# Two half passes for the routing choice, and a new order of expert steps, in a twelve-stage transformer kernel

## What was changed

All of it lies in `capacity_experts_ffn`.

- `choose` works on one half of the tiles at a time (`WT` = 16): `choose(0)` needs the logits of batches 0 to 3 alone, `choose(1)` those of 4 to 7. The logits of the two halves lie in two PSUM banks. The exponential is split too: on ACT `exp(0)` stands behind `normalise(5)`, `exp(1)` behind `normalise(7)`.
- SP stores `rows` in two halves. POOL's gathers wait for both.
- On PE, `turn(0)` moves ahead of `find_slots(3)`, `turn(1)` ahead of `upward(0)`, and `downward(0)` behind `find_slots(4)`, `turn(2)` and `upward(1)`. ACT's copies follow.
- On DVE, `mark(4)` moves behind `read_slots(3)`; in the loop over the experts `mark(e + 4)` stands where `mark(e + 5)` stood, and `weigh(e)` goes ahead of `read_slots(e + 4)`.

```diff
     W = D + KINDS
     NX = 4
+    HALVES = NT // WT
+    HB = B // HALVES
     with ExitStack() as ctx:
         sb = lambda n, shape, dt=F32: ctx.enter_context(nc.sbuf_tensor(f"{tag}_{n}", shape, dt))
...
         logits, probs, mask = (sb(n, [P, NT, KINDS]) for n in ("logits", "probs", "mask"))
         m, r, noop = sb("m", [P, NT]), sb("r", [P, NT]), sb("noop", [P, NT])
-        top = sb("top", [P, NT])
+        top = sb("top", [P, WT])
...
         tile_no, token_no, quarter_no, empty_row = (sb(n, [P, w]) for n, w in (
...
         turned_ps = [xT_ps[:], out_ps[:].rearrange("p q d -> p (q d)")]
-        logits_ps, prefix, total = up[0], up[2], up[3]
+        logits_ps, prefix, total = up[0:HALVES], up[2], up[3]
+        half = lambda h: slice(h * WT, (h + 1) * WT)
...
         with nc.Block() as block:
...
                 sp.wait_ge(s.empty_set, 1)
                 sp.dma_start(by_tile(token_rows)[:, NT:, :], empty[:]).then_inc(s.empty_stored, 16)
-                sp.wait_ge(s.rows_ready, 1)
-                sp.wait_ge(s.xn_ready, NT)
-                sp.dma_start(by_tile(token_rows)[:, 0:NT, :], rows[:]).then_inc(s.rows_stored, 16)
+                for h in range(HALVES):
+                    sp.wait_ge(s.rows_ready, h + 1)
+                    sp.wait_ge(s.xn_ready, WT * (h + 1))
+                    sp.dma_start(by_tile(token_rows)[:, half(h), :], rows[:, half(h), :]).then_inc(s.rows_stored, 16)
                 sp.dma_start(Wi[:], inp["L0_ffn_experts_inter"].rearrange("e d i -> d e i")).then_inc(s.experts_loaded, 16)
                 sp.dma_start(Wo[:], inp["L0_ffn_experts_out"].rearrange("e (c p) d -> p e c d", p=P)
...
                     pe.wait_ge(s.xnT_ready, b + 1)
                     for t in range(TB):
-                        at = (b * TB + t) * KINDS
-                        last = pe.matmul(logits_ps[:, at:at + KINDS], xnT[:, b % 2, t * P:(t + 1) * P],
+                        at = (b % HB * TB + t) * KINDS
+                        last = pe.matmul(logits_ps[b // HB][:, at:at + KINDS], xnT[:, b % 2, t * P:(t + 1) * P],
                                          G.routerT[:], start=True, stop=True)
                     last.then_inc(s.logits_psum, 1)
...
                     if b:
                         route(b - 1)
-                pe.wait_ge(s.masked, 1)
+                pe.wait_ge(s.masked, HALVES)
                 flat = mask[:].rearrange("p t e -> p (t e)")
                 pe.matmul(prefix[:, 0:NT * KINDS], G.upto[:], flat, start=True, stop=True)
...
                 stir(pe, G, up[0][:], 2)
                 find_slots(2)
-                stir(pe, G, up[0][:], 4)
+                stir(pe, G, up[0][:], 8)
+                turn(0)
                 find_slots(3)
-                stir(pe, G, up[0][:], 4)
-                turn(0)
+                turn(1)
                 upward(0)
-                turn(1)
                 for e in range(E):
                     if e + 4 < E:
                         find_slots(e + 4)
-                    if e == 0:
-
-                        downward(0)
                     if e + 2 < E:
                         turn(e + 2)
                     if e + 1 < E:
                         upward(e + 1)
-                    if e:
-                        downward(e)
+                    downward(e)
...
             @block.vector
...
                 te = lambda ap: ap[:, 0:NT * KINDS].rearrange("p (t e) -> p t e", e=KINDS)
...
-                def choose():
-
-                    wide = [P, NT, KINDS]
-                    dve.wait_ge(s.logits_psum, B)
-
-                    dve.wait_ge(s.rstd_ready, B)
-                    do(dve.tensor_tensor(logits[:], logits_ps[:, 0:NT * KINDS].rearrange("p (t e) -> p t e", e=KINDS),
-                                         N.rstd[:].unsqueeze(2).to_broadcast(wide), ALU.mult))
-                    do(dve.tensor_tensor(logits[:], logits[:], G.router_b[:].unsqueeze(1).to_broadcast(wide), ALU.add))
-                    softmax_rows(do, dve, s.shifted, probs[:], logits[:], m[:], NT)
-                    dve.wait_ge(s.exp_ready, 1)
-                    do(dve.tensor_reduce(m[:], probs[:], AX.X, ALU.add))
-                    do(dve.reciprocal(r[:], m[:]))
-                    do(dve.tensor_tensor(probs[:], probs[:], r[:].unsqueeze(2).to_broadcast(wide), ALU.mult))
-                    T = RankTiles(rest=second[:], top=top[:], desc=G.desc[:])
-                    find_first(do, dve, T, probs[:], mask[:], NT)
-                    find_second(do, dve, T, probs[:], mask[:], NT)
-                    do(dve.tensor_scalar(logits[:], probs[:], 0.0, None, ALU.is_gt))
-                    do(dve.tensor_tensor(mask[:], mask[:], logits[:], ALU.mult))
+                def choose(h):
+
+                    at, wide = half(h), [P, WT, KINDS]
+                    dve.wait_ge(s.logits_psum, HB * (h + 1))
+
+                    dve.wait_ge(s.rstd_ready, HB * (h + 1))
+                    do(dve.tensor_tensor(logits[:, at], logits_ps[h][:, 0:WT * KINDS].rearrange("p (t e) -> p t e", e=KINDS),
+                                         N.rstd[:, at].unsqueeze(2).to_broadcast(wide), ALU.mult))
+                    do(dve.tensor_tensor(logits[:, at], logits[:, at], G.router_b[:].unsqueeze(1).to_broadcast(wide), ALU.add))
+                    softmax_rows(do, dve, s.shifted, probs[:, at], logits[:, at], m[:, at], WT)
+                    dve.wait_ge(s.exp_ready, h + 1)
+                    do(dve.tensor_reduce(m[:, at], probs[:, at], AX.X, ALU.add))
+                    do(dve.reciprocal(r[:, at], m[:, at]))
+                    do(dve.tensor_tensor(probs[:, at], probs[:, at], r[:, at].unsqueeze(2).to_broadcast(wide), ALU.mult))
+                    T = RankTiles(rest=second[:, at], top=top[:], desc=G.desc[:])
+                    find_first(do, dve, T, probs[:, at], mask[:, at], WT)
+                    find_second(do, dve, T, probs[:, at], mask[:, at], WT)
+                    do(dve.tensor_scalar(logits[:, at], probs[:, at], 0.0, None, ALU.is_gt))
+                    do(dve.tensor_tensor(mask[:, at], mask[:, at], logits[:, at], ALU.mult))
                     dve.engine_nop().then_inc(s.masked, 1)
-                    do(dve.scalar_tensor_tensor(out=rows[:, :, D:], in0=probs[:], scalar=0.5, in1=mask[:],
+                    do(dve.scalar_tensor_tensor(out=rows[:, at, D:], in0=probs[:, at], scalar=0.5, in1=mask[:, at],
                                                 op0=ALU.mult, op1=ALU.mult))
                     dve.engine_nop().then_inc(s.rows_ready, 1)
...
                     N.aggregate(dve, do, b)
                 do(dve.memset(ones_r[:], 1.0))
-                choose()
+                choose(0)
+                choose(1)
                 dve.wait_ge(s.counted, 6)
                 number()
...
                 mark(3)
                 read_slots(2)
-                mark(4)
                 read_slots(3)
                 dve.wait_ge(s.xn_ready, NT)
                 do(dve.tensor_copy(noop[:], rows[:, :, D + E]))
                 for e in range(E):
-
-                    if e + 5 < E:
-                        mark(e + 5)
+                    if e + 4 < E:
+                        mark(e + 4)
+                    weigh(e)
                     if e + 4 < E:
                         read_slots(e + 4)
-                    weigh(e)
                     if e:
                         for t in range((e - 1) * NT // (E - 1), e * NT // (E - 1)):
...
                     act.activation(xnT[:, b % 2, :], turned_ps[b % 2], ACT.Copy).then_inc(s.xnT_ready, 1)
...
-                def exp():
-                    act.wait_ge(s.shifted, 1)
-                    act.activation(probs[:], probs[:], ACT.Exp).then_inc(s.exp_ready, 1)
+                def exp(h):
+                    act.wait_ge(s.shifted, h + 1)
+                    act.activation(probs[:, half(h)], probs[:, half(h)], ACT.Exp).then_inc(s.exp_ready, 1)
...
                 for b in range(B):
...
                     if b >= 2:
                         normalise(b - 2)
+                exp(0)
                 normalise(B - 2)
-                exp()
                 normalise(B - 1)
+                exp(1)
                 def copy_xT(e):
                     act.wait_ge(s.turned, e + 1)
...
                 copy_xT(0)
+                copy_xT(1)
                 hide(0)
-                copy_xT(1)
                 for e in range(1, E):
                     if e + 1 < E:
...
                 pool.tensor_copy(place16[:], place_no[:]).then_inc(s.counted, 1)
                 pool.wait_ge(s.empty_stored, 16)
-                pool.wait_ge(s.rows_stored, 16)
+                pool.wait_ge(s.rows_stored, 16 * HALVES)
                 for e in range(NX - 1):
                     gather(e)
                 for e in range(E):
```

## What the kernel has to compute

```python
x = x + 0.5 * ffn(layernorm(x))
# ffn: router with 8 outputs, 7 experts with weights and one that does nothing
logits = x @ router_w.T + router_b
probs  = softmax(logits)
mask   = the two largest of each token
...
# each expert takes at most 512 tokens, in the order of the tokens
y_e = relu(x_rows @ inter[e]) @ out[e]      # 128 -> 512 -> 128
out[token] += probs[token, e] * y_e
# the eighth "expert" returns the token itself, weighted by its probability
```

## Where the time went without the edit

| | |
|---|---|
| runs | 2831.82, 2825.27, 2822.75 us |
| median | 2825.27 us |
| the profiled execution | 2831.82 us, its span 2830.0 us |
| mean granted clock of PE | 0.914 of full |
| busy share | PE 83%, DVE 72%, ACT 65%, POOL 33% |
| the stage's first use | about 46 to 169 us of the span |
| its second use | about 292 to 427 us |

### One profiled run, no edit

How to read it: one execution, slowest core, us unless ns; L and a number is a source line. 1 busy time by engine, 2 the same in 40 slices (tenths; PEclk the granted TensorE clock), 3 DMA queues, 4 the chain that set the end, 5 groups by cost and what they waited for, 6 DMA issues and landing times. The chain is left out here.

```text
span 2830.0 us, 44541 instructions
## 1 busy us (share of the span) xinstructions
PE 2343.2 (83%) x13383; PEld 1202.3 (42%) x13383; DVE 2039.1 (72%) x5815; ACT 1843.1 (65%) x4697; POOL 929.5 (33%) x1259
## 2 busy tenths in 40 slices
PE   3768686558888876799999999997868888888888
PEld 3545554412222244444444444445324444444453
DVE  4546637779999947576666666665688899999855
ACT  2223224347777763577777777775559999999955
POOL 2632374444534334300000000004734444444427
PEclk9878596679999986899999999999979999999989
DMA  6420412032232200000000000000011111111001
GB/s 176 122 76 1 152 47 63 9 74 50 51 81 49 53 5 2 29 1 1 1 1 1 1 1 1 1 1 1 1 39 27 31 31 31 31 31 31 1 1 30
DMA packets 227629, 94.65 MB, mean 33 GB/s; under 512 B 175746, under 2 KB 215490, under 8 KB 227394
## 3 DMA queue, kind: packets, MB, share of 16 engines
q1 hardware_dynamic: 218560, 82.61, 12.2%
q0 software_dynamic: 3584, 7.58, 1.0%
q10 hardware_dynamic: 5250, 1.62, 0.3%
HBM read 30.66 MB, written 19.17 MB: 18 GB/s over the span
## 5 line engine op out<-in xcount | busy, mean ns | idle before, releaser
L2563 ACT ACTIVATE s_pT<-s_ps_t 128x512 f32<-128x512 f32 x1024 | 625.5, 639 | 140.7 <-PE s_ps_t L2151 124.0
L2311 DVE TENSOR_REDUCE s_neg_max<-s_ps_a 128x1 f32<-128x512 f32 x1024 | 666.1, 682 | 62.7 <-PE s_ps_a L2117 52.7
L2554 ACT ACTIVATE s_first<-s_ps_a,s_neg_max 128x512 f32<-128x512 f32 x512 | 390.8, 764 | 24.0 <-DVE s_neg_max L2311 22.4
L2163 PE MATMUL s_ps_t<-ident,s_first 128*128 128x128 f32 x2048 | 317.0, 286 | 80.7 <-ACT s_pT L2563 68.4
L2895 DVE CUSTOM_DVE_ANT_0 s_e<-s_ps_a,w_alibi 128x128 f32<-128x128 f32 (+3 forms) x512 | 230.9, 488 | 187.6 <-PE s_ps_a L2740 187.4
L2482 POOL TENSOR_SCALAR s_first<-s_first,s_rec 128x512 f32<-128x512 f32 x128 | 232.1, 1814 | 365.5 <-DVE s_rec L2317 359.5
L3011 ACT ACTIVATE s_e<-s_e,s_neg_max 128x128 f32<-128x128 f32 (+3 forms) x512 | 282.9, 555 | 41.7 <-DVE s_neg_max L2895 40.3
L2117 PE MATMUL s_ps_a<-s_lanesT 64*128 64x512 bf16 x1024 | 275.8, 402 | 38.5 <-DMA s_lanesT<-n_lanes 21.7
L2163 PEld LDWEIGHTS s_ps_t<-ident,s_first 128*128 128x128 f32 x2048 | 221.6, 142 | 179.9 <-ACT s_pT L2563 137.2
L2181 PE MATMUL s_ps_o<-s_pT,n_v_pad 128*32 128x512 f32 x2048 | 278.4, 617 | 12.3 <-ACT s_oT L2569 12.3
L3021 ACT ACTIVATE s_pT<-s_ps_t 128x512 f32<-128x512 f32 (+3 forms) x512 | 195.9, 434 | 123.8 <-PE s_ps_t L2752 123.3
(11 more groups left out here) (423 smaller groups left out, 4097.4 us busy)
## 6 DMA issues: line engine op xcount, KB each, us to landing
s_y_rows<-s_zeros SPq DMA_DIRECT2D x4, 2048.0 KB, 10.6
s_parts<-s_y_rows SPq DMA_DIRECT2D x32, 256.0 KB, 4.1
s_token_rows<-s_rows SPq DMA_DIRECT2D x2, 2176.0 KB, 9.7
s_Wi<-L_ffn_experts_inter SPq DMA_DIRECT2D x2, 1792.0 KB, 15.4
x<-L_attn_x SPq DMA_DIRECT2D x4, 512.0 KB, 8.2
out<-x SPq DMA_DIRECT2D x8, 256.0 KB, 2.3
s_lanesT<-n_lanes SPq DMA_TRANSPOSE x64, 4.7
s_shiftedT<-n_lanes SPq DMA_TRANSPOSE x64, 2.4
```

Of the source, the lines that this page charges most:

```text
L2163: last = pe.transpose(st[n % NK][:, t * P:(t + 1) * P], first[:, p % NF, 2 * t + a, i * P:(i + 1) * P], G.ident[:])
L2311: dve.tensor_reduce(neg_max[:, column(n):column(n) + 1], sa[n % NA][:], AX.X, ALU.max, negate=True).then_inc(s.max_ready, 1)
L2554: act.activation(first[:, g % NF, n % PU, :], sa[n % NA][:], ACT.Exp, bias=neg_max[:, n:n + 1], accum_out=sum1[:, n % (NR * PU):n % (NR * ...
L2563: act.activation(pT[:, n % NP, :], st[n % NK][:], ACT.Exp).then_inc(s.probs_ready, 1)
```

## Forecast, written ahead of the run

POOL was taken to bound the early expert rounds, DVE working alone before the mask. Halves 4.5, rounds 28.4 and clock 10.2 sum to 43.1 us, on 2825.3 giving 2868, range 2848 to 2888.

## On the chip

Change in run time: +1.6%.

| | before | after |
|---|---|---|
| median of the runs, us | 2824.01 (4 runs, 2820.98 to 2831.82) | 2871.28 (4 runs, 2870.70 to 2874.26) |
| time / span of the profiled execution, us | 2831.8 / 2830.0 | 2877.28 / 2875.5 |
| stage, first use, us | 124.8 | 149.2 |
| stage, second use, us | 137.1 | 157.0 |
| all other stages together, us | 2521.9 | 2524.2 |

The ratio is 1.0161, with a 95% interval of 1.0138 to 1.0183: the kernel became slower, by 47 us between the medians. All 19 runs on record of the kernel after lie between 2854.76 and 2879.68. The forecast was 2868. The stages are measured from the semaphore clear that opens one to the clear that opens the next. Of the 45.5 us between the two spans, 44.2 lie in the two uses of the changed stage.

What follows compares the result with a forecast made beforehand.

Steps and rivals of the forecast that it cites:

- The mask: DVE choosing in halves: mask 3.7 us later in the first use, 0.8 in the second, +4.5 in all.
- y(0): First expert round: downward(0) behind turn(2) and upward(1) makes y(0) 7.8 us late.
- the cover: On PE, upward(0) behind turn(1) ends by about 104.5, ahead of turn(2), which waits for gather(2) until 106.77.
- POOL's first wait: POOL, ready for scatter(0) at 110.91, waits 4.3 us for y(0) at 114.9.
- The ring: weigh, read_slots, mark, find_slots, turn, upward, downward, weigh: rounds of 14.3 then 15.6 us; y(2) 14.2 late per use.
- The clock: PE at half clock behind three new idle stretches and upward(0): 5.1 us per use, 10.2 in all; bounds 0 and 40.
- The ports: Marks moved off POOL's gathers give back 0.9 us each; counted as nothing because POOL waits for y(0) anyway.
- rival 4: POOL stays the bound, moved marks give back 4.7 us per use: faster, 2814 us; needs y(0) by 111; chance 0.04.
- Rival 1: Expert rounds stretch as forecast but PE's clock stays up: 2858 us; chance 0.20.
- Rival 2: Only the first round costs, the ring being shorter than POOL's pair: 4.3 us twice plus 4.5, 2838 us; chance 0.07.
- Rival 3: No visible change, all hidden: 2825 us; needs a downward(0) that does not wait for gather(2); chance 0.04.
- The waits on PE: Sign: PE waits 5 to 6 us each for the marks ahead of find_slots(5) and find_slots(6).

Runs made afterwards that it cites:

- exp_early: Kernel after with ACT's exp(0) moved ahead of normalise(5); 2855.78 us, ratio 1.0157 to the kernel before.
- downward_only: Kernel before with only downward(0) moved behind turn(2) and upward(1) on PE; 2842.02 us against 2818.14, ratio 1.0075.
- marks_only: Kernel before with only DVE's new order of mark, weigh and read_slots; 2850.53 us, ratio 1.0100.
- marks_ahead: Kernel after with the marks a round ahead again, weigh(e) still ahead of read_slots(e + 4); 2843.14 us against 2814.32 of the kernel before, ratio 1.0096.
- stir_fill: Kernel after with PE's idle waits filled by matmuls whose result nothing reads; 2850.32 us, ratio 1.0120 to the kernel before.
- turns_back: Kernel after with turn(0), turn(1) and ACT's copies put back as before; 2867.34 us, ratio 1.0140 to the kernel before.

## Review

### Why the prediction held, and where it did not

Time and sign came out as forecast, 2868 against 2871.28. The sum was 43.1; the two uses grew by 44.2. The path was the one named, but the closeness of the sum is in part luck, as two of its terms missed in opposite directions (below). Step by step:

**The mask.** Predicted 3.7 and 0.8 later, measured 3.6 and 0.6. DVE stood 3.35 us for `exp(0)` (predicted 3.4), ended by ACT. In `exp_early` 2.0 of the 3.6 went away with that wait. Right for these executions; the 0.8 hangs on the slow routing that the second use of the kernel before had, and with fast routing it is 3.6 to 4.1.

**`y(0)`.** Predicted 7.8 late, and 0.85 more by the clock; measured 8.2 and 8.0. `downward_only` shows that the cause is the one named: alone it made `y(0)` 7.7 late in the first use, and 9.9 in the second with a slow `upward(1)`. The prediction also said that moving `turn(0)` and `turn(1)` "hardly matters". That is so for PE's order taken by itself (108.3 with `downward(0)` moved alone, 108.2 with the turns moved as well). Where `downward(0)` stays in its place they cost 3.9 and 3.8, and in the whole change 3.2 in one use and 0.6 in the other. The reason given, POOL's queue of gathers until 110, does not hold: with the turns alone moved POOL had that queue, and the end was 3.9 late.

What failed is the cover, on both of its sides. The prediction let `upward(0)` end "by about 104.5", ahead of `turn(2)` at 106.77. It took 6.33 in place of 3.6 behind its wait, and ended at 108.7, which is 106.1 on the clock of the kernel before, whose mask came 2.6 earlier; `find_slots(4)`, left out of this step, adds 0.97. And the issues of gather(2) ended 1.0 us sooner behind the mask than before (32.5 against 33.5), as one `mark` had left the gathers, a term that the sum put at nothing. So PE and not the gather held `turn(2)`. The two errors nearly cancel: `upward(1)` started 35.8 behind the mask, against 35.4 before, and `y(0)` came near the predicted time. That is luck.

**POOL's first wait.** Predicted 4.3, measured 6.97. `y(0)` was made at 117.92 and not at 114.9, of which 2.6 is the later first gather (88.97 against 86.36); and POOL came to scatter(0) at 111.72 and 0.30, as its 16 gather issues took 22.75 us in place of 24.25. The remaining 0.8 lies between the end of `y(0)` and the scatter. The sum does not change by this, since POOL only waits longer.

**The ring.** Predicted: 14.3, then 15.6, with 1.3 for the clock in each: 15.6 and 16.9. Measured 16.4 and 17.4 in the first use, 15.6 and 17.0 in the second. Every link of the first sum is in the rows above within 0.1 of its predicted length, but for `turn` and `upward` at half clock: 0.90 for 0.5 and 5.33 for 3.44, 2.3 us where the prediction had 1.3. `marks_only` shows that DVE's order alone makes the ring. `marks_ahead`, with `weigh(e)` still ahead of `read_slots(e + 4)`, shows that it is the late mark in that order, and that the rest of the change doesn't make one. In round 3 `find_slots` ends, and the lateness stays: predicted.

**The clock.** The mechanism was right, the term mis-sized: 5.1 per use was predicted, and `stir_fill` took 7.9 and 6.0 off. In the first use the 7.9 is 2.0 up to `y(0)` (predicted 0.85, half of 1.7), 3.2 in the two rounds of the ring (2.6) and 2.7 behind `y(2)` (1.7). The price of 1.7 came from `upward(4)` before, which was slow for part of its length only the earlier trace rows. An `upward` that is slow throughout takes 6.1 to 6.3, and costs 2.5 to 2.7. In the first use there are two such, `upward(0)` (6.33) and that behind the wait ahead of `turn(6)` (6.31); in the second they took 5.55 and 6.09. `downward` took 3.73 to 3.84 in every run, so the upper bound of 40 was far off: in the windows above the clock is back at 128 to 130, as `downward(1)` starts.

**The sum.** Without the clock the forecast had 32.9 us: 4.5 for the halves and 28.4 for the rounds. The runs show 30.4: 4.2 ahead of the mask, and 12.9 and 13.3 left behind it in `stir_fill`. The clock had 10.2, and 13.9 was measured. The forecast was 2.5 too high in the one and 3.7 too low in the other, and so only 1.1 off in all.

The parts of the change alone, in the first use: halves 3.6 + 1.3, DVE's order 13.8, PE's order 9.0: 27.7. Together they cost 24.4. They are not additive, it seems because some pay for the same thing: a slow `upward(0)` is in each of the three (5.97, 5.92, 6.12), and a slow `upward(5)` in the last two (6.28, 4.87), and each occurs once in the whole.

**The ports.** In the first use `mark(4)` has left gather(1) and stands beside gather(2), where `mark(5)` stood, and no `mark` is left beside gather(3). The 16 gather issues took 1.5 us less (2.9 in the second use), not the 4.7 of rival 4: four of them still took 1.40 to 1.82. The Trainium skill (SBUF — State Buffer, Who interferes with whom) says that VectorE in a two-port mode and GpSimd exclude each other for a whole instruction. The trace agrees in so far as issues beside a `mark` are longer. But the two of 1.82, at 94.84 and 103.67, stand beside its last instruction, a TENSOR_TENSOR of 1.22 us, and no row shows in which mode that runs; the rule as the cause is not shown. A part of the cost was moved and not removed: beside the new `mark(5)` at 119.73 to 122.5 two scatter issues took 1.27 and 1.81, where they take 0.97 to 1.00 alone.

The prediction gave the shorter gathers no worth "as POOL waits for `y(0)` anyway". It overlooked that `y(0)` itself waits for gather(2): in `turns_back` they brought `y(0)` forward by 1.5. In the kernel after this was not seen, since the slow `upward(0)` held PE. Rival 4 fell for the reason given: `y(0)` was not there by 111.

**The other rivals.** Rival 1 (full clock throughout) is nearly what `stir_fill` makes by hand, and it saves 13.9 us over both uses. Rival 2 (only the first round costs) is what `marks_ahead` makes: its loss from mask to end is 10.7 and 11.5, not 4.3. One reason is in the rows of PE's order alone. There `turn(4)`, which stands ahead of `upward(3)` and `downward(2)`, waits for gather(4), and POOL issues that behind scatter(0): so a late `y(0)` makes `y(2)` late again. The other is the clock: in `marks_ahead`, first use, `upward(0)`, (3) and (5) took 6.00, 5.21 and 6.34, 6.7 us above three times 3.60. What each of the two costs was not separated. Rival 3 needed `downward(0)` free of gather(2).

The waits on PE were predicted at 5 to 6 us and measured at 5.46 and 6.84, for `find_slots(5)` and `find_slots(6)`.

What stays open: why the parts together cost 3.3 us less than their sum in the first use is argued from the timelines, not shown. The moves of the turns cost 3.2 in one use and 0.6 in the other; the slow `upward(1)` in the second use of `turns_back` accounts for most of the difference, but why an `upward` is slow in one execution and fast in the next is not known.

### What to carry to other kernels

Before a job is moved in a hand-written order, look for the ring: if engine A's job of round e + 1 now stands behind its wait for engine B's round e, and B's round e + 1 begins with a wait for that job, the round takes the sum of all links, however short each engine's own share is. Add the links from rows, and compare with the period of the engine that bounds now (here 14.3 and 15.6 against POOL's 10.2). A preparation that is a round ahead breaks it; it needs a second buffer, which both kernels had here.

Price each new idle time of PE by the work that comes directly behind it, at its full slow length (2.7 us for an `upward` of 3.6), and not by a row that was slow for a part of its length; and where a step is said to cost nothing since it is in the shadow of a transfer, work out when it ends with its own slow clock, not only when it starts.

### What the runs showed of the chip beside this

The spread of the runs has a place. Besides `upward(0)`, two stretches come in two lengths with the same code. The routing of the second use has its last router matmuls 26.1 us after the stage's start in the kernel before, and 16.0 to 16.7 in others; the last stage took 99.8 to 101.1 in some profiled executions and 84.9 to 87.9 in others. The difference is the clock. Windows of the kernel before, then of `marks_only`, over the routing of the second use:

```profile
297.00:303.00 6.00, 6.00 (x27) 5.14 (x27) 5.69 (x41) 3.61 (x9) 5.07 (x11) 0.50 1.03 385
303.00:309.00 6.00, 6.00 (x26) 5.15 (x27) 0.32 (x4) 3.64 (x9) 4.97 (x16) 0.50 0.32 116
309.00:315.00 6.00, 6.00 (x27) 5.24 (x28) 0.00 (x0) 3.64 (x10) 0.00 (x0) 0.50 0.14 46
```

```profile
297.00:303.00 6.00, 3.17 (x13) 2.54 (x12) 1.68 (x3) 0.00 (x0) 0.00 (x0) 0.50 0.00 0
303.00:309.00 6.00, 5.84 (x31) 4.76 (x32) 5.57 (x38) 1.88 (x4) 4.24 (x8) 0.66 0.70 258
309.00:315.00 6.00, 6.00 (x52) 5.52 (x52) 5.18 (x37) 6.00 (x16) 5.01 (x12) 1.00 1.04 385
```

The stage starts at 291.6 in the first and at 302.7 in the second, and both come to it at half clock. In the first PE is busy for all of 18 us and the granted clock stays at 0.50 (1.2 GHz); in the second it is 0.66 in the second window and 1.00 (2.4 GHz) in the third. In 6 us PE does 27 instructions of the routing in the one and 52 in the other. What decides between the two was not tried. It is why the total of one execution could mislead here by 10 to 24 us (10 for the routing, 14 for the last stage), about the size of the effects looked for, and why the stages were cut at the mask. The profiled executions of the kernels before and after both had the slow routing and the slow last stage, so their spans can be compared.
